# A fused AdaLN block: both feed-forward products by one level of Strassen's seven-product scheme

**Profiler page.** One profiled execution on the slowest core, in us unless ns is written; L12 is line 12 of the kernel. 1 busy time (PEld: TensorE's weight loads), 2 busy tenths in 40 slices (PEclk: granted clock), 3 DMA queues, 4 the chain that ended last, 5 costly groups with the idle time before them and its releaser, 6 DMA issues.

```text
span 2870.4 us, 33447 instructions
## 1 busy us (share of the span) xinstructions
PE 2768.0 (96%) x12896; PEld 1272.0 (44%) x12896; DVE 1326.0 (46%) x1951; ACT 709.7 (25%) x1013; POOL 430.1 (15%) x300
## 2 busy tenths in 40 slices
PE   5999999999799999999999999999999999999999
PEld 2444444444344444444444444444444444444444
DVE  7876667678553333333333333333333333333332
ACT  3235444343332121211112121111212111121211
POOL 0113333367540000000000000000000000000000
PEclk9999999999899999999999999999999999999999
DMA  6232324232560000000000000000000000000000
GB/s 251 103 120 89 134 89 147 90 120 86 178 235 1 30 1 30 7 23 30 1 30 1 30 0 30 30 1 30 1 30 1 30 16 15 30 1 30 0 16 15
DMA packets 73972, 150.75 MB, mean 53 GB/s; under 512 B 19288, under 2 KB 35928, under 8 KB 66272
## 3 DMA queue, kind: packets, MB, share of 16 engines
q1 hardware_dynamic: 73504, 148.02, 14.7%
q0 software_dynamic: 320, 0.53, 0.1%
HBM read 102.38 MB, written 46.16 MB: 52 GB/s over the span
## 4 chain that ended last, share of the span: by engine, by line
PE 77%; DVE 3%; issue 2%; POOL 2%; ACT 1%; DMA 1%; POOLq 0%; DVEq 0%; ACTq 0%
PE bank L1149 17%; PE bank L1151 17%; PE bank L1150 17%; PE bank L1306 8%; PE bank L1304 8%; PE bank L1305 8%; PE bank L1157 1%; POOL arena L529 1%; PE bank L1267 1%; PE bank L1268 1%; PE bank L1269 1%; POOL arena L572 1%; DVE arena L809 1%; PE bank L1193 1%; DVE arena L1018 1%
## 5 line engine op out<-in xcount | busy, mean ns | idle before, releaser
L1149 PE MATMUL bank<-arena 128*128 128x512 f16 x2816 | 1070.4, 380 | 49.4 <-ACT arena L611 23.3
L1151 PE MATMUL bank<-arena 128*128 128x512 f16 x2816 | 1069.8, 380 | 6.1 <-issue 6.1
L1150 PE MATMUL bank<-arena 128*128 128x512 f16 x2816 | 1070.3, 380 | 0.0
L1106 DVE SCALAR_TENSOR_TENSOR arena<-bank,arena 128x512 f32<-128x512 f32 x256 | 192.2, 751 | 713.6 <-ACT arena L758 713.6
L1149 PEld LDWEIGHTS bank<-arena 128*128 128x128 f16 x2816 | 276.2, 98 | 396.1 <-ACT arena L611 28.7
L1151 PEld LDWEIGHTS bank<-arena 128*128 128x128 f16 x2816 | 276.2, 98 | 334.1 <-issue 3.2
L1150 PEld LDWEIGHTS bank<-arena 128*128 128x128 f16 x2816 | 276.1, 98 | 325.9 <-issue 3.7
L758 ACT ACTIVATE arena<-bank,arena 128x512 f32<-128x512 f32 x256 | 175.9, 687 | 880.8 <-PE bank L1151 880.8
L611 ACT ACTIVATE arena<-arena 128x512 f16<-128x512 f32 (+2 forms) x280 | 208.0, 743 | 731.4 <-DVE arena L1111 723.6
L1304 PE MATMUL bank<-arena 128*128 128x512 f16 x1024 | 388.1, 379 | 0.0
L1305 PE MATMUL bank<-arena 128*128 128x512 f16 x1024 | 388.1, 379 | 0.0
(11 more groups left out here) (115 smaller groups left out, 1714.0 us busy)
## 6 DMA issues: line engine op xcount, KB each, us to landing
arena<-x SPq DMA_DIRECT2D x32, 1024.0 KB, 5.6
arena<-x_scratch SPq DMA_DIRECT2D x17, 1024.0 KB, 4.8
arena<-w SPq DMA_DIRECT2D x16, 1024.0 KB, 9.8
x_scratch<-arena SPq DMA_DIRECT2D x16, 1024.0 KB, 3.9
out<-arena SPq DMA_DIRECT2D x15, 1024.0 KB, 4.3
w_scratch<-arena SPq DMA_DIRECT2D x24, 512.0 KB, 7.8
arena<-w2t SPq DMA_DIRECT2D x8, 1024.0 KB, 5.8
arena<-w_scratch SPq DMA_DIRECT2D x4, 2048.0 KB, 15.9
```

The lines of the kernel that those rows point to most:

```text
L1106: nc.vector.scalar_tensor_tensor(out=buf, in0=ps[bank_ffn(k)][:, :], scalar=un_gate, in1=buf, op0=ALU.mult, op1=ALU.mult).then_inc(gated, 1)
L1149: nc.tensor.matmul(psum, a_hi, b_hi, start=(i == 0), stop=False)
L1150: nc.tensor.matmul(psum, a_hi, b_lo, start=False, stop=False)
L1151: last = nc.tensor.matmul(psum, a_lo, b_hi, start=False, stop=(i == len(pairs) - 1))
```

**Old kernel.**

| what | value |
|---|---|
| time, median of 3 runs | 2874.36 us (2872.39 to 2875.0) |
| time of the profiled execution | 2872.24 us |
| its span | 2870.4 us |
| busy TensorE, weight load, VectorE, ScalarE, GpSimd | 2768.0, 1272.0, 1326.0, 709.7, 430.1 us |
| matmuls in the span | 12896 |
| chain that ended last, by engine | PE 77%, DVE 3%, issue 2%, POOL 2%, ACT 1% |
| busy in 1500 to 2000 us: TensorE, VectorE, ScalarE, GpSimd | 495.23, 185.25, 94.12, 25.31 us |
| busy in 300 to 600 us: the same | 286.74, 200.57, 133.19, 110.93 us |
| granted TensorE clock, mean | 0.990 |

**Reference program.**

```python
# x: (4, 2048, 512) float32
h = layernorm(x) * (1 + ca) + sa
x = x + ga * time_mix(h, Wr, Wk, Wv, Wo, ...)       # first half, not in this change
h = layernorm(x) * (1 + cb) + sb
up_gate = einsum('bsd,hd->bsh', h, W1)              # 512 -> 2048
up_lin  = einsum('bsd,hd->bsh', h, W3)              # 512 -> 2048
hidden  = silu(up_gate) * up_lin
hidden  = fwht(hidden)                              # Walsh-Hadamard along 2048, scaled
x = x + gb * einsum('bsh,dh->bsd', hidden, W2)      # 2048 -> 512
```

**Patch.** Two token tiles now go together through the second phase, and each of the two products is cut into a 2 by 2 block scheme and made of seven block products in place of eight. The hidden product is cut along its inner dimension of 512, into linear and gate weights, and into the two token tiles; the output product is cut into the two token tiles, along the hidden channels and along the 512 output columns. Sums of weight blocks and of operand blocks (S1 to S4, T1 to T4) are made on GpSimd in float32 and split into float16 pairs afterwards, as before on ScalarE (high) and VectorE (low). Partial products that several outputs share stay in a PSUM bank that goes on accumulating; ScalarE copies its value out in between. The operands of the output product become (128 x 14 x 512) float16, the output product's matmuls have 256 moving columns in place of 512, W1, W3 and W2 are streamed from DRAM through three and four buffers in place of staying on chip, and the loop of the second phase is unrolled. The scaled range of the split operands is a quarter of what it was. The preparation in the first phase makes the weight sums too.

```diff
-SLOTS = [*range(10), "t0", 10, 11, "t1", *range(12, HC)]
+TOP_SUM = TOP / 4
+NS = NT // 2
+HALF = HC // 2
+PAIRS = HALF // 2
+A11, A12, A22, S1, S2, S3, S4 = range(7)
+B11, B21, B22, T1, T2, T3, T4 = range(7)
...
+            def load_w13(g):
+                if g >= 3:
+                    sp.wait_ge(p3_ready, g - 2)
+                sp.dma_start(w13_buf[g % 3].rearrange("p k i w -> p (k i w)"),
+                             w13_dram[g % HC].rearrange("p k w -> p (k w)")).then_inc(w13_in[g % 3], 16)
...
 @block.gpsimd
+            def combine_w13(n):
...
+                nc.gpsimd.tensor_tensor(s1, a21, a22, ALU.add).then_inc(comb, 1)
+                nc.gpsimd.tensor_tensor(s3, a11, a21, ALU.subtract).then_inc(comb, 1)
+                pool.wait_ge(comb, 4 * done + 1)
+                nc.gpsimd.tensor_tensor(s2, s1, a11, ALU.subtract).then_inc(comb, 1)
+                pool.wait_ge(comb, 4 * done + 3)
+                nc.gpsimd.tensor_tensor(s4, a12, s2, ALU.subtract).then_inc(comb, 1)
...
+            def hidden_sums(hb, it):
+                q, odd = divmod(it - 2, 2)
...
+                if not odd:
...
+                    nc.gpsimd.tensor_tensor(s3, x, y, ALU.subtract).then_inc(s_done, 1)
+                else:
+                    pool.wait_ge(hid1_done, m + 2)
+                    nc.gpsimd.tensor_tensor(s1, y, up1[(m + 1) % 4], ALU.add).then_inc(s_done, 1)
+                    pool.wait_ge(s_done, 4 * pair + 2)
+                    nc.gpsimd.tensor_tensor(s2, s1, x, ALU.subtract).then_inc(s_done, 1)
+                    pool.wait_ge(s_done, 4 * pair + 3)
+                    nc.gpsimd.tensor_tensor(s4, up0[(m + 1) % 4], s2, ALU.subtract).then_inc(s_done, 1)
...
 @block.scalar
+            def high_hidden(hb, it):
...
+                def sums(q, pair):
+                    act.wait_ge(s_done, 4 * pair + 4)
+                    copy(parts(hid_op[q])[:, 0, S3:S4 + 1], hid_sum[:, 2:4]).then_inc(hid_hi, 1)
+                if not odd:
+                    if q > 0:
+                        sums(q - 1, pair - 1)
+                    act.wait_ge(hid0_done, m + 1)
+                    copy(hid_op[q][:, 2 * A11], up0[m % 4]).then_inc(hid_hi, 1)
+                else:
+                    act.wait_ge(hid0_done, m + 2)
+                    copy(hid_op[q][:, 2 * A12], up0[(m + 1) % 4]).then_inc(hid_hi, 1)
+                    act.wait_ge(hid1_done, m + 2)
+                    copy(hid_op[q][:, 2 * A22], up1[(m + 1) % 4]).then_inc(hid_hi, 1)
+                    act.wait_ge(s_done, 4 * pair + 3)
+                    copy(parts(hid_op[q])[:, 0, S1:S2 + 1], hid_sum[:, 0:2]).then_inc(hid_hi, 1)
...
+            def hidden_step(hb, it):
...
+                    copy(up0[m % 4], bank_chain(m)[:, :]).then_inc(p1_copied, 1)
...
+                    nc.scalar.activation(act1[(m - 1) % 2], gate1, ACT.Sigmoid, scale=un_gate).then_inc(sig1_done, 1)
+                if it >= 2:
+                    high_hidden(hb, it)
...
+                    nc.scalar.activation(act0, bank_chain(m - 1)[:, :], ACT.Sigmoid, scale=un_gate
+                                         ).then_inc(sig0_done, 1)
...
+                    copy(up1[m % 4], bank_chain(m)[:, :]).then_inc(u2_copied, 1)
...
+                    copy(gate1, bank_chain(m)[:, :]).then_inc(u3_copied, 1)
...
 @block.vector
+            def low_hidden(hb, it):
...
+                    nc.vector.tensor_tensor(hid_op[q][:, 2 * A12 + 1], up0[(m + 1) % 4], hid_op[q][:, 2 * A12],
+                                            ALU.subtract).then_inc(hid_lo, 1)
...
+                    nc.vector.tensor_tensor(parts(hid_op[q])[:, 1, S1:S2 + 1], hid_sum[:, 0:2],
+                                            parts(hid_op[q])[:, 0, S1:S2 + 1], ALU.subtract).then_inc(hid_lo, 1)
...
+            def hidden_step(hb, it):
...
+                    nc.vector.tensor_tensor(gate1, gate1, bank_d(m - 1)[:, :], ALU.add).then_inc(c22_done, 1)
...
+                    nc.vector.scalar_tensor_tensor(out=a1, in0=gate1, scalar=un_gate, in1=a1, op0=ALU.mult,
+                                                   op1=ALU.mult).then_inc(act1_done, 1)
...
+                    nc.vector.tensor_tensor(up0[m % 4], up0[m % 4], bank_a[:, :], ALU.add).then_inc(c11_done, 1)
+                if it >= 2:
+                    low_hidden(hb, it)
...
+                    nc.vector.scalar_tensor_tensor(out=act0, in0=bank_chain(m - 1)[:, :], scalar=un_gate, in1=act0,
+                                                   op0=ALU.mult, op1=ALU.mult).then_inc(act0_done, 1)
...
+                    nc.vector.scalar_tensor_tensor(out=x, in0=x, scalar=un_up, in1=act0, op0=ALU.mult, op1=ALU.mult
+                                                   ).then_inc(hid0_done, 1)
...
+                    nc.vector.tensor_tensor(y, y, bank_d(m - 1)[:, :], ALU.add).then_inc(c12_done, 1)
...
+                    nc.vector.scalar_tensor_tensor(out=y, in0=y, scalar=un_up, in1=a1, op0=ALU.mult, op1=ALU.mult
+                                                   ).then_inc(hid1_done, 1)
...
 @block.tensor
+            def hidden_product(psum, m, w, h, first, last):
+                buf = w13_buf[m % 3]
+                for kk in range(2):
+                    nc.tensor.matmul(psum[:, :], buf[:, kk, 2 * w, :], hop[:, h, 2 * kk, :], start=(first and kk == 0),
+                                     stop=False, skip_group_check=True)
+                    nc.tensor.matmul(psum[:, :], buf[:, kk, 2 * w, :], hop[:, h, 2 * kk + 1, :], start=False, stop=False,
+                                     skip_group_check=True)
+                    end = nc.tensor.matmul(psum[:, :], buf[:, kk, 2 * w + 1, :], hop[:, h, 2 * kk, :], start=False,
+                                           stop=(last and kk == 1), skip_group_check=True)
+                return end
...
+            def hidden_step(hb, it):
+                m = HALF * hb + it
+                pe.wait_ge(w13_in[m % 3], 16 * (m // 3 + 1))
...
+                if m >= 2:
+                    pe.wait_ge(act0_done, m - 1)
...
+                hidden_product(bank_chain(m), m, A11, B11, True, False).then_inc(p1_ready, 1)
...
+                hidden_product(bank_a, m, A12, B21, True, True).then_inc(p2_ready, 1)
+                if it > 0:
+                    fourth(m - 1)
...
+                pe.wait_ge(p1_copied, m + 1)
...
+                hidden_product(bank_chain(m), m, S2, T2, False, False).then_inc(p6_ready, 1)
...
+                hidden_product(bank_d(m), m, S1, T1, True, False)
+                if it > 0:
+                    third(m - 1)
+                pe.wait_ge(u2_copied, m + 1)
+                hidden_product(bank_chain(m), m, S3, T3, False, False).then_inc(p7_ready, 1)
...
+            def down_product(hb, i, psum, tp, a, qs, first, last):
...
+                for q in qs:
+                    for tc in range(2):
...
+                        nc.tensor.matmul(out_half, hi, w[:, :, q, 0, :], start=(first and q == 0 and tc == 0), stop=False,
+                                         skip_group_check=True)
+                        nc.tensor.matmul(out_half, hi, w[:, :, q, 1, :], start=False, stop=False, skip_group_check=True)
+                        end = nc.tensor.matmul(out_half, lo, w[:, :, q, 0, :], start=False,
+                                               stop=(last and q == PAIRS - 1), skip_group_check=True)
+                return end
...
+            for hb in range(2 * NS):
+                for it in range(HALF):
+                    hidden_step(hb, it)
+                down(hb, hb % 2 == 1 and hb < 2 * NS - 1)
```

More of the change, by code:

```diff
@@ L95, in adaln_block_kernel @@
         small = place(190, [P, 512])
[L97 to L106, removed]
+        hop = place(0, [P, 7, 4, T], F16)
+        w13_buf = [place(28 + 7 * i, [P, 2, 14, P], F16) for i in range(3)]
+        xh = [place(49 + 8 * i, [P, TC, D]) for i in range(2)]
+        h_sum = place(65, [P, 7, T])
+        gate_b = place(79, [P, 2, T])
+        hid_op = [place(kb, [P, 14, T], F16) for kb in (114, 128, 100, 86)]
+        up0 = [place(142 + 2 * i, [P, T]) for i in range(4)]
+        up1 = [place(kb, [P, T]) for kb in (150, 152, 154, 204)]
+        x1 = [place(158 + 8 * i, [P, TC, D]) for i in range(2)]
+        hid_sum = place(174, [P, 4, T])
+        w2_buf = [place(kb, [P, 4, PAIRS, 2, 64], F16) for kb in (192, 196, 200, 182)]
+        gate1 = place(186, [P, T])
+        act0 = place(188, [P, T])
+        act1 = [place(83, [P, T]), place(156, [P, T])]
         wmod_first = place(118, [P, KC, 2 * D])
@@ L265, in adaln_block_kernel @@
         prep2_out = sem("prep2_out")
-        w13_in = [sem(f"w13_in{i}") for i in range(4)]
+        comb = sem("comb")
+        comb2 = sem("comb2")
+        w13_in = [sem(f"w13_in{i}") for i in range(3)]
         w2_in = [sem(f"w2_in{i}") for i in range(4)]
+        xh_in = [sem(f"xh_in{i}") for i in range(2)]
         x1_in = [sem(f"x1_in{i}") for i in range(2)]
+        gate_b_in = sem("gate_b_in")
         ln2_stat = sem("ln2_stat")
```

(141 more changed lines are left out.)

650 lines of the change are left out of this document (411 added, 239 removed).

**Estimate beforehand.** The prediction took TensorE to set the time of the second phase. From 2874 us it took off 248 us of matmuls and added 52 us (32 in the hidden steps, about 20 elsewhere): 2678 us, range 2630 to 2770 us.

**Outcome.** The edit saved 3.2% of the run time.

The changed kernel takes 2780.78 us (median of 4 runs, 2776.36 to 2783.35) against 2873.88 us before: a ratio of 0.9675, 95% interval 0.9658 to 0.9692, or 93 us less. The forecast was 2678 us. The profiled execution took 2783.35 us, with a span of 2781.5 us.

A forecast was written before the change was run, and what follows sets the result against it.

The forecast's parts named there:

- the term of 248 us: Second phase: seven eighths of the matmul columns remain, which removes about 248 us from TensorE, all of it on the path.
- the assumption on the short matmuls: Second phase: weight loads still hide behind matmuls of 256 columns, so 5376 of them take about 578 us.
- about 20 us for the change of phase, the output product's starts and a longer tail: Change of phase, output product's starts and end of the kernel: together about 20 us added.
- 0.5 us lost a pair: Hidden steps, second phase: TensorE waits on late VectorE, 0.5 us a pair of steps, 32 us in 64 pairs.
- The chain named: Second phase: hidden value, sums, high part, sigmoid, copy out of the bank; TensorE waits on it when VectorE is late.
- The way to the other side: Second phase: sums stretch VectorE, ScalarE and GpSimd over 22.5 us a pair, setting the pace; about 2900 us; slower 0.10.

**Why the prediction was right in direction and wrong in size.**

**The main cause of the outcome.** TensorE set the time of the second phase, and the seven-product scheme took an eighth of its columns away: the work of eight hidden steps and their output product takes 109.3 us where it took 124.1 us, and the matmuls follow each other at 0.216 us (512 columns) and 0.109 us (256 columns) without a gap. Over the phase that is about 240 us (9216 at 0.2155 us, 1986 us, against 5376 at 0.216 and 5376 at 0.109 us, 1747 us). Some 150 us of it went again, 82 in the first phase, the switch to the second phase included, and the rest in the second phase, most of it at the output products. 89 us of the span were left (93 us of the median).

**Right: the term of 248 us, which came to about 240, and the assumption on the short matmuls.** That weight loads still hide behind 256 columns was assumed, and the trace bears it out. The Trainium skill, "TensorE: Matmul & The Clock Gate", section "Back-to-back issue gap", lists 262 cycles for 256 columns in its table for an isolated matmul at 2.4 GHz, by which an estimate is 109 ns; the trace agrees with 0.109 us, here with a weight load before each.

**Wrong: "about 20 us for the change of phase, the output product's starts and a longer tail".** This term was mis-sized, and it left a part out: what it names measured about 104 us in place of 20 (27 at the switch, 73 at the output products and the waits for weights behind them, 4 in the tail). The preparation of the weights in the first phase, 54 us, was not priced at all, though the change makes its block sums there and splits 3584 columns a tile in place of 2048. (Together that is some 9 us more than the 150, by which the second phase's other losses fell.) It costs 43 us in the stretch with W1 and W3 and 11 us in that with W2; the switch costs 27 us more. In the W1 and W3 part the cause is shown: moving GpSimd's subtraction of 3.1 us from the end of a tile to a place where GpSimd waits brought 28.8 us back, with all work done. In the changed kernel VectorE's two subtractions take 5.23 us there, since the first stands still until the second of two subtractions on GpSimd ends. Leaving GpSimd's four sums of weight blocks out brought only 8.6 us. The Trainium skill, "SBUF — State Buffer", section "Who interferes with whom", says that a VectorE instruction with two inputs in on-chip memory contends with a GpSimd instruction that reads there, and that the shared ports are an exclusive lock; the trace agrees (1.28 us for the two without GpSimd's subtraction beside them).

The output products and the loads behind them cost 73 us, not a part of 20: in the seven output products that carry transposes for the next two token tiles TensorE stood about 8 us before transposes whose banks ScalarE and VectorE freed late in their order (54.8 us in all) and restarted at the lower clock. Moving two of the four transposes in each of them behind the fourth block product alone gave 26.2 us, as the streamed weights then came late by 32.9 us, queued behind 4.5 MB of other loads; with their loads issued first as well the kernel took 2707.89 us, 72.9 us less than the changed kernel. The tail grew by about 4 us (from the end of the last matmul to the end of the span, 6.4 us before and 10.4 us after).

**Wrong: "0.5 us lost a pair" in the hidden steps.** VectorE was put at 16 to 18 us of a pair's 18.1, with a wait of TensorE of 0.5 us a pair, 32 us in all. In a pair of hidden steps without a wait for loads VectorE is busy for 14.58 us, and no hidden step other than the very first waits for it. The estimate took 1.06 us as what a subtraction costs beside GpSimd. That is the mean of a group in the kernel before of which some 60 of 88 take 0.7 us and the others 1.0 to 2.9 us; in the changed kernel one subtraction takes 0.684 us and another 1.022 us, by what GpSimd does at that moment. The chain named was real, but it bites only at the end of a half block (eight hidden steps and their output product): with GpSimd's sums of hidden blocks left out the kernel took 2747.19 us, and the transposes' wait fell from 54.8 to 22.8 us while the steps kept their time. So the sums did cost 33.6 us, about the 32 of the forecast, by luck, as they cost it in another place.

**The way to the other side did not come.** For a time of about 2900 us the chain of VectorE, ScalarE and GpSimd was to stretch a pair of steps to over 22.5 us; a pair takes 18.12 us, with TensorE busy all through.

**Open.** The 11 us in the stretch with W2 (TensorE waits 20.3 us for GpSimd's butterflies there, 10.1 us before) and the 27 us of the switch (10.2 us of it a wait for the first operands' split) are read from the traces; no run took them apart. Nor was it tried whether all the moves together add up.

**What to carry to other kernels.**

When a change takes work from the engine that sets the time, price what it puts on every stage, the preparation too, and not only on the loop it shortens: here the loop gave its full 15 us for every eight steps and their output product, and over half of it went elsewhere. At a seam read the order of each in-order engine: a transpose, a split or a load that stands one place too early or too late holds everything behind it. After one wait is gone, look for the one that it hid; the streamed weights showed up only when the transposes were out of the way.

**What the runs showed of the hardware.**

- VectorE and GpSimd do not share evenly. Beside GpSimd's subtraction of 4.08 us, two subtractions of VectorE took 5.23 us in place of 1.28 us, and an operation on 128 x 4 took 1.75 to 2.73 us in place of 0.17. Operations that read one operand from PSUM kept their 0.67 to 0.75 us.
- A matmul of 256 columns with its own weight load starts every 0.109 us; the 0.099 us load hides.
- After a wait of 1.8 us TensorE's clock was up; after waits of 4.8 and 7.9 us it restarted at the lower level (0.61 us for 512 columns in place of 0.39, 0.42 us for 256 in place of 0.27).
- A load of 896 KB that takes 4.6 us as a rule took 14 us behind 4.5 MB issued within 3 us ahead of it.
